# One buffer for sums, widened factors and dump, and a product and scan in two halves, in a graph-attention kernel

**Profile.** How to read it: one execution, slowest core, us unless ns; L and a number is a source line. 1 busy time by engine, 2 the same in 40 slices (tenths; PEclk the granted TensorE clock), 3 DMA queues, 4 the chain that set the end, 5 groups by cost and what they waited for, 6 DMA issues and landing times.

```text
span 4226.6 us, 43637 instructions
## 1 busy us (share of the span) xinstructions
PE 784.0 (19%) x3577; PEld 765.8 (18%) x3577; DVE 2334.2 (55%) x3208; ACT 1297.9 (31%) x927; POOL 3162.0 (75%) x3343
## 2 busy tenths in 40 slices
PE   4202121212121212121212121111121121212110
PEld 4202121212121212121212121111121121212110
DVE  7115555556565656565656565656565555555553
ACT  3202333333232333232323232323232323233320
POOL 6777777777777777777777777777777777777757
PEclk7555555555555555555555555555555555555555
DMA  7404444444444444444444444454545454545444
GB/s 206 151 11 140 132 156 133 149 140 152 138 153 137 150 141 146 143 144 147 145 145 145 145 136 154 132 158 132 158 132 158 132 158 132 157 133 157 132 143 144
DMA packets 245762, 602.25 MB, mean 142 GB/s; under 512 B 129213, under 2 KB 153884, under 8 KB 228652
## 3 DMA queue, kind: packets, MB, share of 16 engines
q1 hardware_dynamic: 125560, 371.43, 24.6%
q0 software_dynamic: 108160, 224.91, 21.0%
q10 hardware_dynamic: 11700, 3.09, 0.4%
HBM read 361.50 MB, written 237.62 MB: 142 GB/s over the span
## 4 chain that ended last, share of the span: by engine, by line
POOL 44%; issue 23%; DMA 12%; ACTq 7%; SPq 7%; DVE 5%; PE 2%; ACT 1%; POOLq 0%; DVEq 0%
POOL rows L477 41%; DMA rows<-table,src_c 6%; DMA src_c<-in_src 5%; ACTq L677 5%; SPq L405 4%; POOL seeds L480 2%; ACTq L671 1%; POOL dump L477 1%; SPq L399 1%; PE banks L572 1%; DVE xn L840 1%; SPq L432 1%; PE banks L565 1%; DMA dump<-running,last_idx 0%; DVE top L903 0%
## 5 line engine op out<-in xcount | busy, mean ns | idle before, releaser
L477 POOL DMA_INDIRECT rows<-table,src_c x3033 | 2866.4, 945 | 931.3 <-issue 908.4
L611 PE MATMUL banks<-wscore,feat_c 128*128 128x8 f32 x3250 | 714.4, 362 | 3192.2 <-DVE banks L985 3170.5
L611 PEld LDWEIGHTS banks<-wscore,feat_c 128*128 128x128 f32 x3250 | 702.6, 331 | 3204.2 <-DVE banks L985 3013.6
L903 DVE TENSOR_TENSOR_SCAN sums<-fade_w,banks 128x3432 f32<-128x3432 f32 (+1 forms) x126 | 913.4, 7249 | 4.3
L686 ACT ACTIVATE expd<-expo 128x100 f32<-128x100 f32 (+1 forms) x126 | 36.0, 286 | 2462.5 <-DVE expo L970 2462.5
L702 ACT ACTIVATE dump<-sums 128x3300 f32<-128x3300 f32 (+1 forms) x126 | 774.0, 6143 | 0.3 <-DVE sums L903 0.3
L985 DVE TENSOR_TENSOR banks<-rows,banks 128x3300 f32<-128x3300 f32 (+2 forms) x126 | 743.7, 5903 | 0.0
L954 DVE TENSOR_TENSOR att<-att,own 128x4 f32<-128x4 f32 x92 | 15.5, 169 | 1070.9 <-DMA rows<-table,src_c 1070.9
L694 ACT ACTIVATE fade_w<-fade 128x3432 f32<-128x3432 f32 (+1 forms) x126 | 383.3, 3042 | 81.3 <-DVE fade L979 81.3
L955 DVE TENSOR_TENSOR att<-att,rows 128x100 f32<-128x100 f32 (+2 forms) x126 | 40.9, 324 | 396.7 <-DMA rows<-table,src_c 396.6
L477 POOL DMA_INDIRECT dump<-running,last_idx x98 | 99.9, 1020 | 31.7 <-issue 28.3
(11 more groups left out here) (147 smaller groups left out, 782.3 us busy)
## 6 DMA issues: line engine op xcount, KB each, us to landing
running<-dump SPq DMA_DIRECT2D x124, 1700.0 KB
feat_c<-in_feats SPq DMA_DIRECT2D x125, 832.0 KB
own<-table SPq DMA_DIRECT2D x6016, 0.5 KB
own<-table ACTq DMA_DIRECT2D x5760, 0.5 KB
rows<-table,src_c POOLq DMA_INDIRECT x3033, 2.5
rows<-in_x SPq DMA_DIRECT2D x21, 448.0 KB, 3.9
table<-tab SPq DMA_DIRECT2D x14, 462.0 KB, 5.2
out<-fade_w SPq DMA_DIRECT2D x14, 448.0 KB, 4.6
```

Source lines behind the costliest of these rows:

```text
L477: return pool.indirect_dma_start(to, None, rows_of, bass.IndirectOffsetOnAxis(ap=idx, axis=0))
L611: last = pe.matmul(banks[:, 7, SCORES + i * 2 * H:SCORES + (i + 1) * 2 * H], feat_c[:, b, i, :], wscore[:, :, :].rearrange("p a h -> p (a ...
L903: return dve.tensor_tensor_scan(dst_ap, factors, plus, 0.0, ALU.mult, combine)
```

**Timings so far.**

| what | before |
|---|---|
| time, median of 3 runs | 4226.31 us (4222.46 to 4226.39) |
| profiled execution: its own time / its span | 4229.0 us / 4226.6 us |
| busy share: POOL, DVE, ACT, PE | 75%, 55%, 31%, 19% |
| scan into `sums` (L903, DVE), 126 times | 7.25 us each |
| product into `terms` (L985, DVE), 126 times | 5.90 us each |
| dump of the sums (L702, ACT), 126 times | 6.14 us each |
| widening of `fade` (L694, ACT), 126 times | 3.04 us each |
| DMA, mean over the span | 142 GB/s |

**Task.**

```
hn = maximum(layernorm(x), 0)
h  = (hn @ W_node.T).reshape(N, 4, 32);  e = (edge_attr @ W_edge.T).reshape(E, 4, 32)
att = sum(concat[h[src], h[dst], e] * a, axis=-1);  att = where(att > 0, att, 0.2 * att)
m  = maximum(segment_max(att, dst), 0);  ex = exp(att - m[dst])
denom = segment_sum(ex, dst) + (E - deg) * exp(-m)
out = x + segment_sum((ex / denom[dst]) * h[src], dst)
```

**Change tried.**

`sums`, `fade_w` and `dump` had two buffers each, used by chunks in turn, and now have one. The product and the scan of a chunk are done for heads 0 and 1 and then for heads 2 and 3, with `terms` in four PSUM banks instead of seven; `terms_ready` is signalled after the second product. ScalarE dumps a chunk right after that chunk's widening, where it did so after the next chunk's; its own-row fetches are split around the dump. SyncE stores a chunk's dump between the two halves of its own-row fetches, where it did so after both. Buffers of the prologue move into a new `arena`, or into `sums`, `fade_w` and `dump`.

```diff
-        fade_w = sb("fade_w", [P, 2, H, HW, SLOTS])
-        sums = sb("sums", [P, 2, H, HW, SLOTS])
-        dump = sb("dump", [P, 2, CHUNK, RW])
+        fade_w = sb("fade_w", [P, H, HW, SLOTS])
+        sums = sb("sums", [P, H, HW, SLOTS])
+        dump = sb("dump", [P, CHUNK, RW])
+        arena = sb("arena", [P, ARENA])
...
-        terms = psum[:, 0:H * HW * SLOTS].rearrange("p (h w s) -> p h w s", h=H, w=HW)
+        H2 = H // 2
+        terms = psum[:, 0:H2 * HW * SLOTS].rearrange("p (h w s) -> p h w s", h=H2, w=HW)
...
-            fourwise(sp, T, load_and_fetch, store_running, lag=2, after=2)
-            store_running(T, T % 2, T // 2)
+            def load_fetch_store(t, b, before, r, turn):
+                load_chunk(t, b, before, r, turn)
+                fetch_half(t, 0, r, turn)
+                if not (isinstance(t, int) and t < 2):
+                    store_running(t - 2)
+                fetch_half(t, 1, r, turn)
+
+            fourwise(sp, T, load_fetch_store, after=3)
+            for t in range(T - 2, STEPS):
+                store_running(t)
...
             def widen(t, b):
...
-                at_least(act, summed, t - 1)
+                at_least(act, summed, t)
...
             def empty(t, b, before, r, turn):
...
                 act.wait_ge(summed, t + 1)
-                at_least(act, dumped[b], 16 * before)
+                at_least(act, dumped, 16 * t)
...
-            def weights(t, b, before, r, turn):
+            def weigh_fetch_empty(t, b, before, r, turn):
                 exps(t, b)
                 widen(t, b)
-
-            def empty_and_fetch(t, b, before, r, turn):
+                fetch_half(t, 0, r, turn)
                 empty(t, b, before, r, turn)
...
+                fetch_half(t, 1, r, turn)
...
-            fourwise(act, STEPS, weights, empty_and_fetch, after=6)
+            fourwise(act, STEPS, weigh_fetch_empty, after=6)
...
-                dve.tensor_copy(terms_t[:, :, :, 0], sums_old[:, :, :, old])
-                if own_j is not None:
-                    dve.tensor_tensor(terms_t[:, :, :, n], own_h, share_t[:, :, g:n].to_broadcast([P, H, HW]), ALU.mult)
-                dve.tensor_tensor(terms_t[:, :, :, 1:g + 1], rows_h, share_t[:, :, None, 0:g].to_broadcast([P, H, HW, g]), ALU.mult).then_inc(terms_ready, 1)
-
-                dve.wait_ge(terms_ready, t + 1)
-                dve.wait_ge(fade_wide, t + 1)
-                at_least(dve, dump_ready, t - 1)
-                scan(flat4(sums_t), flat4(narrow4(fade_w[:, b, :, :, :], slots)), flat4(terms_t), ALU.add).then_inc(summed, 1)
+                for half in range(2):
+                    of = slice(half * H2, (half + 1) * H2)
+                    if half:
+                        dve.wait_ge(half_summed, t + 1)
+                    dve.tensor_copy(terms_t[:, :, :, 0], sums_old[:, of, :, old])
+                    if own_j is not None:
+                        dve.tensor_tensor(terms_t[:, :, :, n], own_h[:, of, :], share_t[:, of, g:n].to_broadcast([P, H2, HW]), ALU.mult)
+                    product = dve.tensor_tensor(terms_t[:, :, :, 1:g + 1], rows_h[:, of, :, :], share_t[:, of, None, 0:g].to_broadcast([P, H2, HW, g]), ALU.mult)
+                    if half:
+                        product.then_inc(terms_ready, 1)
+                        dve.wait_ge(terms_ready, t + 1)
+                        scan(flat4(sums_t[:, of, :, :]), flat4(wide_t[:, of, :, :]), flat4(terms_t), ALU.add).then_inc(summed, 1)
+                    else:
+                        product.then_inc(half_terms, 1)
+                        dve.wait_ge(half_terms, t + 1)
+                        dve.wait_ge(fade_wide, t + 1)
+                        at_least(dve, dump_ready, t)
+                        scan(flat4(sums_t[:, of, :, :]), flat4(wide_t[:, of, :, :]), flat4(terms_t), ALU.add).then_inc(half_summed, 1)
```

More of the change, by code:

```diff
@@ L34 @@
 AT_ONCE = 32
+ARENA = 22604
 GROUP = 7
@@ L115, in gnn_kernel @@
         head_column = sb("head_column", [QP, QT])
-        in_part = sb("in_part", [QP, QT, P], BF16)
-        before_column = sb("before_column", [QP, QT, KT + 1], BF16)
         later = sb("later", [P, P])
@@ L120, in gnn_kernel @@
         earlier = sb("earlier", [P, 1])
-        signs = sb("signs", [P, 2, PIECE])
         piece = sb("piece", [P, KT])
@@ L138, in gnn_kernel @@
         last_idx = sb("last_idx", [P, 2, OUT_GROUP], I32)
-        xn = sb("xn", [P, 2, GROUP, D])
         st = sb("st", [P, GROUP, 6])
@@ L145, in gnn_kernel @@
         rstd = sb("rstd", [P, NG, GROUP])
-        ht = sb("ht", [P, 2, GROUP * D])
-        tab = sb("tab", [P, TABS, GROUP, RW])
         re_i = sb("re_i", [P, 5], I32)
@@ L183, in gnn_kernel @@
         fade = sb("fade", [P, 2, H, SLOTS])
-        fade_w = sb("fade_w", [P, 2, H, HW, SLOTS])
-        blank = sb("blank", [P, RUN * H // ZERO_PARTS])
-        sums = sb("sums", [P, 2, H, HW, SLOTS])
-        dump = sb("dump", [P, 2, CHUNK, RW])
[L188 to L192, removed]
@@ L193, in gnn_kernel @@
-        zeros = blank[:, :]
+        fade_w = sb("fade_w", [P, H, HW, SLOTS])
+        sums = sb("sums", [P, H, HW, SLOTS])
+        dump = sb("dump", [P, CHUNK, RW])
+        arena = sb("arena", [P, ARENA])
+        fade_flat = fade_w[:, :, :, :].rearrange("p h w s -> p (h w s)")
+        sums_flat = sums[:, :, :, :].rearrange("p h w s -> p (h w s)")
+        dump_flat = dump[:, :, :].rearrange("p c w -> p (c w)")
+        X_HALF = KT * D // 2
+        PROBE = GROUP * PIECE
+        TAB_AT = X_HALF + PROBES * PROBE
@@ new lines, in gnn_kernel @@
+        XN_AT = TAB_AT + TABS * GROUP * RW
+        assert XN_AT + 2 * GROUP * D <= ARENA
+        x_all = [rows[:, :, :, :].rearrange("p b c w -> p (b c w)")[:, 0:X_HALF], arena[:, 0:X_HALF]]
+        probe_rows = [arena[:, X_HALF + i * PROBE:X_HALF + (i + 1) * PROBE].rearrange("p (i e) -> p i e", e=PIECE).bitcast(I32)
+                      for i in range(PROBES)]
+        tab = arena[:, TAB_AT:XN_AT].rearrange("p (i k w) -> p i k w", i=TABS, k=GROUP)
+        xn = arena[:, XN_AT:XN_AT + 2 * GROUP * D].rearrange("p (b k d) -> p b k d", b=2, k=GROUP)
@@ L194, in gnn_kernel @@
+        ht = sums_flat[:, 0:2 * GROUP * D].rearrange("p (b d) -> p b d", b=2)
+        in_part = fade_flat[0:QP, 0:QT * P // 2].bitcast(BF16).rearrange("p (q n) -> p q n", q=QT)
+        before_column = fade_flat[0:QP, QT * P // 2:QT * (P + KT + 1) // 2].bitcast(BF16).rearrange("p (q n) -> p q n", q=QT)
+        zeros = dump_flat[:, 0:RUN * H // ZERO_PARTS]
+        signs = dump_flat[:, RUN * H // ZERO_PARTS:RUN * H // ZERO_PARTS + 2 * PIECE].rearrange("p (b e) -> p b e", b=2)
         src_all = feat_c[:, :, :, :].rearrange("p b i e -> p (b i e)").bitcast(I32)[:, 0:RUN]
@@ L195, in gnn_kernel @@
         own_bytes = own[:, :, :].bitcast(mybir.dt.uint8)
-        x_all = [rows[:, :, :, :].rearrange("p b c w -> p (b c w)")[:, 0:KT * D // 2],
-                 fade_w[:, :, :, :, :].rearrange("p b h w s -> p (b h w s)")[:, 0:KT * D // 2]]
         def as_groups(buffer, width):
             return buffer[:, 0:2 * OUT_GROUP * width].rearrange("p (b k w) -> p b k w", b=2, k=OUT_GROUP)
-        fin_rows = as_groups(dump[:, :, :, :].rearrange("p b c w -> p (b c w)"), RW)
+        fin_rows = as_groups(dump_flat, RW)
@@ L205, in gnn_kernel @@
         x_g = as_groups(rows[:, :, :, :].rearrange("p b c w -> p (b c w)"), D)
-        y_g = as_groups(fade_w[:, :, :, :, :].rearrange("p b h w s -> p (b h w s)"), D)
+        y_g = as_groups(fade_flat, D)
         d1 = sb("d1", [P, OUT_GROUP, H])
@@ L221, in gnn_kernel @@
         psum = banks[:, :, :].rearrange("p a n -> p (a n)")
-        terms = psum[:, 0:H * HW * SLOTS].rearrange("p (h w s) -> p h w s", h=H, w=HW)
+        H2 = H // 2
+        terms = psum[:, 0:H2 * HW * SLOTS].rearrange("p (h w s) -> p h w s", h=H2, w=HW)
         share = banks[:, 7, 0:H * CHUNK].rearrange("p (h c) -> p h c", h=H)
         SCORES = 128
-        assert H * HW * SLOTS <= 7 * 512 and H * CHUNK <= SCORES
+        assert H2 * HW * SLOTS <= 4 * 512 and H * CHUNK <= SCORES
         def pair(name):
@@ L256, in gnn_kernel @@
             sem("summed"))
-        dump_ready, dumped = sem("dump_ready"), pair("dumped")
+        dump_ready, dumped, half_terms, half_summed = sem("dump_ready"), sem("dumped"), sem("half_terms"), sem("half_summed")
         src_all_in, own_picked, own_turned, own_scaled, own_out, own_sp_in, own_act_in = (
@@ L343, in narrow, with narrow4 @@
             return flat(ap)[:, 0:H * slots].rearrange("p (h s) -> p h s", h=H)
-        def narrow4(ap, slots):
-            return flat4(ap)[:, 0:H * HW * slots].rearrange("p (h w s) -> p h w s", h=H, w=HW)
+        def narrow4(ap, slots, heads=H):
+            return flat4(ap)[:, 0:heads * HW * slots].rearrange("p (h w s) -> p h w s", h=heads, w=HW)
         @block.sync
@@ L426, in _, with store_running @@
             sp.wait_ge(seeds_ready, 16)
-            def store_running(t, b, before, r=0, turn=0):
```

(53 more changed lines are left out.)

**Outcome.** New time over old: 1.0015, so close to no change.

| | before | after |
|---|---|---|
| time, median of 20 runs each | 4227.59 us (4222.46 to 4230.29) | 4233.18 us (4230.30 to 4237.81) |
| ratio to before | | 1.0015, 95% interval 1.0008 to 1.0022 |
| profiled execution: own time / span | 4229.0 / 4226.6 us | 4230.8 / 4228.1 us |
| end of the last row gather | 4061.7 us | 4063.8 us |
| start of the last dump | 4073.0 us | 4079.1 us |

The change costs 5.6 us, 3.4 to 9.3 by the interval. The two profiled executions differ by 1.5 us of span only, because their last stage, which the change leaves alone, differs by 4.1 us the other way: a few gathers there take 1.6 to 1.8 us where most take 0.94, nine in the trace of before and three in that of after (two more take 1.2 and 1.4).

What follows compares the result with a forecast made beforehand. GpSimd's row gathers were taken as the bound, 3798 of 4226.6 us, with the loop unchanged. At the end, two holds of 2.2 us and 1 us for halving gave 4226.3 + 5.5 = 4232 us, range 4225 to 4241.

Steps and rivals of the forecast that it cites:

- GpSimd sets the time of the loop, and no new wait arises there: Chunk loop: 3033 row gathers of 0.945 us, 0.307 us before each, set the time; nothing there gets faster or slower.
- The prologue is unchanged too: Prologue before the loop: it gets other addresses and no new wait.
- The index load goes out at nearly the old time: SyncE in the loop: load follows the second product, 2019.6 against 2019.23 before, with 11 us to spare.
- The dump of the last full chunk holds the next exponentials by 2.2 us: End of loop: 6.6 us of dumping after the scan ending at 4049.1 moves exponentials from 4053.9 to about 4056.1.
- the dump of the 16-column part those of the last part by 2.2 us: Last part: the 16-slot dump, about 4.4 us, stands where 2.5 us of VectorE work stood, +2.2 us.
- Halving costs 1 us at the end: Last chunks: halving product and scan twice adds 1 us before the last dump.
- its two holds: End of loop: ScalarE's dumps hold the exponentials after the last full chunk and for the last part, +2.2 us each.
- The strongest way to a slower time: SyncE in the loop: store, loads and own-row fetches slip until indices land late, 1 us per 125 chunks, 4357 us.
- the load was no longer behind the store: SyncE in the loop: the index load, formerly held up by dump and store, goes out at nearly the old time.

**Why the prediction was right.**

The prediction was 4232 us, 5.5 us more, with everything at the end and nothing in the loop; measured were 4233.2 us and 5.6 us more. The main cause is ScalarE's new order at the end of the chunk loop: a chunk's sums are now copied out (dumped) before the exponentials of the next chunk, and with the last, short chunks VectorE waits for those exponentials. In the traces this holds them up by 1.3 and 1.5 us. With ScalarE's order alone put into the kernel before, it took 4233.15 us against 4226.98; with that order in the loop but the old one for the last three chunks, 4228.28 against 4227.07. In the traces of these two, 15.8 and 11.4 us pass from the end of the last row gather to the start of the last dump, the stretch called the end here; before it was 11.3 us, after the change 15.2 us.

- GpSimd sets the time of the loop, and no new wait arises there: right. Its idle time in front of 3033 gathers is 931.4 us after and 931.3 us before. The halved scans take 3.70 us each, twice that being 0.15 us more than the whole one (7.25 us), and VectorE, which waits for rows in each chunk, has the time. The prologue is unchanged too: the first row gather starts at 142.7 us in both traces.
- The index load goes out at nearly the old time: right, 10.2 us after the chunk's first product begins, where it was 9.8 us.
- The dump of the last full chunk holds the next exponentials by 2.2 us, and the dump of the 16-column part those of the last part by 2.2 us: right in kind, too large in size. From the end of a scan to the next exponentials it was 4.85 and 2.47 us before and is 6.16 and 3.95 us after: +1.3 and +1.5 us. The forecast counted both copies of a dump one after the other, 6.6 and 4.4 us, and some 0.4 and 0.3 us more that it does not account for (4049.1 + 6.6 is 4055.7, not 4056.1, and 4.4 - 2.5 is 1.9, not 2.2). Measured, the exponentials start 6.1 and 3.9 us after the dump does, while the small copy of the maxima is still running (4057.58 to 4057.96, the exponentials at 4057.75). That the hold is passed on to the end was shown by making these two dumps twice: 10.1 us more for 10.1 us of copies.
- Halving costs 1 us at the end: about right, 0.4 us in each of the last three pairs of product and scan, 1.2 us in all. With the halves alone the end grew by 1.0 us, and the kernel took 4228.06 us against 4226.98, within the scatter.
- The sum of these is 2.8 + 1.2 = 4.0 us, which is what the end shows (15.2 - 11.3). The median shows 5.6 us, with an interval from 3.4 to 9.3. The other 1.6 us are not traced to a cause: the row gathers ended 2.1 us later in the trace after, but in a second trace of the kernel before they ended 0.5 us later too, and in those of changed kernels with the same loop time 0.0 to 10.2 us later. So it was partly luck that the forecast of 5.5 us came this close: its two holds were 1.6 us too large together, and as much came from elsewhere.
- A candidate for that rest, which the prediction does not have and no run settles: VectorE took the last full chunk's rows 29.6 us before the end of the last gather in the two traces of before and in that of after, but 27.4 to 27.7 us before it with ScalarE's order alone, with that order in the loop only, and with the dumps made twice. With the dumps behind the next exponentials such a delay went into the 2.0 us that VectorE otherwise waits for the next rows (the end took 11.4 us with the new order in the loop only); with the dumps ahead of them it lengthened the end (15.8 us with the order alone). So the new order also spends a slack. How often the rows come late, and why, is not shown; with the moved store alone they did too (27.7 us), so it does not take ScalarE's order.
- The strongest way to a slower time was said to be that store, loads and fetches on SyncE slip behind one another, at 1 us a chunk, to 4357 us: it did not happen, but it is real. With the store moved between the two halves of the fetches and ScalarE's order left as before, the kernel took 4423.9 us against 4227.0, with GpSimd waiting 221 us for indices, up to 4.5 us at a time. ScalarE's earlier dump, which costs the end its 2.8 us, is what keeps the moved store harmless, as far as the trace after shows it: there the dump is done 2.0 us before SyncE comes to store it (the two moves by themselves were not run together). The prediction saw that the load was no longer behind the store, but not that this hung on the dump's new place.

The Trainium skill, "Trainium Kernel Development and Optimization", section Best Practices, advises to "Double-buffer for performance", so as to overlap DMA with compute. In the loop of this kernel the second buffers bought nothing that the traces show: after the change ScalarE's dumps wait for the sums and for nothing else (1406.6 us of idle time, all of it put down to the scan), VectorE's 252 halved scans have 8.7 us of idle time in front of them in all, and GpSimd, which sets the time, waited no longer. It was at the end, where in the trace of before the exponentials of the last two parts follow at 19.7 and 12.6 us, that the order that came with one buffer had a price.

**What to carry to other kernels.**

An order that is free in the steady loop can sit on the path in the last iterations, where they are shorter and another engine sets the time: price the drain of a loop from its own rows. When a change moves the same step on two engines, ask what each move would do alone: one may be harmless only because of the other, as the store on SyncE and the dump on ScalarE here. And for a few us in 4000, compare a stretch of the trace between two events near the change; spans of single executions moved by more than the effect.

**What the runs showed of the hardware.**

Equal gathers do not take equal time from one execution to the next. The 3033 row gathers averaged 945 to 946 ns in seven of the traces, all of kernels whose GpSimd program in the loop is the same, and 949 ns in one, at the same granted clock (0.51). There they were busy for 2876.8 us against 2866.4 to 2868.7 in the others, 8 to 10 us more, and that execution took 9.7 us more than the median of its kernel. In the last stage, 5 to 9 of 98 gathers took 1.2 to 1.9 us, at places that differ between traces; the stage took 4.1 us less in the profiled execution of after than in that of before, and its 98 gathers together 4.1 us less (95.8 against 99.9).

ScalarE's copies of nearly the same number of elements take different times. In the trace of before the widening, which writes 3432 elements one behind the other, takes 3.06 us in the full chunks, and the dump, which writes 3300 elements with a step of 136, 6.19 us. The two also read differently, the widening one short row again and again and the dump each row of the sums once; no run tells the two apart.
